# Attention with two query tiles per group of heads, and four banks for the last output tiles of each scan

**Trace summary.** One profiled execution on the slowest core, in us unless ns is written; L12 is line 12 of the kernel. 1 busy time (PEld: TensorE's weight loads), 2 busy tenths in 40 slices (PEclk: granted clock), 3 DMA queues, 4 the chain that ended last, 5 costly groups with the idle time before them and its releaser, 6 DMA issues. The chain is left out here.

```text
span 6798.0 us, 95011 instructions
## 1 busy us (share of the span) xinstructions
PE 5695.4 (84%) x34688; PEld 3658.7 (54%) x34688; DVE 4691.1 (69%) x5792; ACT 4237.0 (62%) x6305; POOL 2482.3 (37%) x1098
## 2 busy tenths in 40 slices
PE   6989999998798578999578888886999578888883
PEld 2437777775343443444466666663444366666661
DVE  2328888887422544554699999993444599999992
ACT  1217777776210433554699998982555599999990
POOL 0000000000000000000499999990000299999993
PEclk8999999999899789999799999998999799999996
DMA  5443333331422433333656565642433555556554
GB/s 197 149 138 80 77 81 73 81 74 66 162 98 104 157 141 121 146 143 130 180 145 160 158 161 154 167 137 102 148 139 127 159 156 155 152 156 158 155 143 178
DMA packets 608876, 918.78 MB, mean 135 GB/s; under 512 B 104984, under 2 KB 252568, under 8 KB 607908
## 3 DMA queue, kind: packets, MB, share of 16 engines
q1 hardware_dynamic: 596964, 887.49, 43.8%
q0 software_dynamic: 5120, 16.78, 0.7%
q10 hardware_dynamic: 6336, 8.52, 0.4%
HBM read 582.01 MB, written 330.59 MB: 134 GB/s over the span
## 5 line engine op out<-in xcount | busy, mean ns | idle before, releaser
L1605 POOL TENSOR_TENSOR scan_hC<-scan_h,scan_Crep 128x1024 f32<-128x1024 f32 x1024 | 2395.7, 2371 | 2662.3 <-DVE scan_h L1772 2634.7
L1716 ACT ACTIVATE scan_a<-scan_dt,scan_A 128x512 f32<-128x512 f32 x2048 | 1368.1, 697 | 90.9 <-DVE scan_h L1772 73.6
L1639 PE MATMUL scan_y<-ident,scan_hC 128*128 128x128 f32 x8192 | 1113.4, 279 | 299.7 <-POOL scan_hC L1605 294.3
L1639 PEld LDWEIGHTS scan_y<-ident,scan_hC 128*128 128x128 f32 x8192 | 903.5, 141 | 688.7 <-POOL scan_hC L1605 639.2
L1772 DVE TENSOR_TENSOR_SCAN scan_h<-scan_a,scan_carry,scan_h 128x512 f32<-128x512 f32 x1024 | 1216.9, 1261 | 19.3 <-ACT scan_a L1716 16.4
L1772 DVE TENSOR_TENSOR_SCAN scan_h<-scan_a,scan_h 128x512 f32<-128x512 f32 x1024 | 1155.5, 1200 | 57.8 <-ACT scan_a L1716 57.1
L1692 ACT COPY scan_h<-scan_drive 128x1024 f32<-128x1024 f32 x1024 | 1041.8, 1017 | 168.4 <-PE scan_drive L1627 155.8
L1627 PE MATMUL scan_drive<-scan_Bd,scan_dT 128*128 128x256 f32 x4096 | 749.7, 305 | 128.4 <-ACT scan_h L1692 76.3
L1627 PEld LDWEIGHTS scan_drive<-scan_Bd,scan_dT 128*128 128x128 f32 x4096 | 557.9, 192 | 180.7 <-issue 95.3
L787 DVE CUSTOM_DVE_ANT_0 att_sm<-att_S,att_mneg 128x1024 f32<-128x1024 f32 x512 | 622.1, 1215 | 19.7 <-POOL att_mneg L715 14.8
L843 ACT ACTIVATE att_pr<-att_sm,att_nmax 128x1024 f32<-128x1024 f32 x512 | 593.4, 1159 | 46.0 <-DVE att_nmax L787 45.2
(11 more groups left out here) (146 smaller groups left out, 5917.0 us busy)
## 6 DMA issues: line engine op xcount, KB each, us to landing
scan_dT<-scratch_dtuT SPq DMA_DIRECT2D x512, 256.0 KB, 5.6
scratch_dtuT<-ssmin_dT SPq DMA_DIRECT2D x128, 512.0 KB, 3.3
scan_Crep<-scratch_bc SPq DMA_DIRECT2D x64, 1024.0 KB, 9.8
att_q<-scratch_q_split SPq DMA_DIRECT2D x256, 128.0 KB, 4.6
att_k<-scratch_k_split SPq DMA_DIRECT2D x256, 128.0 KB, 4.8
scratch_uD<-ssmin_uD SPq DMA_DIRECT2D x64, 512.0 KB, 3.4
scratch_z<-ssmin_zt SPq DMA_DIRECT2D x128, 256.0 KB, 2.1
scratch_dt<-ssmin_dt SPq DMA_DIRECT2D x64, 512.0 KB, 2.6
```

Of the source, the lines that this page charges most:

```text
L1605: nc.gpsimd.tensor_tensor(hC[k % 2][:], of, Crep[:, 2 * p:2 * p + 2, :], ALU.mult).then_inc(s["scaled"].handle, 1)
L1639: last = nc.tensor.matmul(y[j][:, t, :], hC[k % 2][:, i, t * P:(t + 1) * P], ident[:], start=(p == 0 and i == 0 and t == 0), stop=False, i ...
L1716: nc.scalar.activation(a[(2 * k + i) % 3][:], dt[j][:], ACT.Exp, scale=A[:, m, 2 * p + i:2 * p + i + 1]).then_inc(s["decayed"].handle, 1)
```

**Timings so far.**

| | before |
|---|---|
| time, median of 3 runs | 6799.26 us (6796.62 to 6813.69) |
| profiled execution: its own time, span | 6799.88 us, 6798.0 us |
| busy share of the span: PE, DVE, ACT, POOL | 84%, 69%, 62%, 37% |
| attention, first and last start of the sums over keys | 515.5 and 1641.6 us |
| 790 to 1075 us: PE, DVE, ACT busy | 278.71, 244.66, 223.70 of 285 us, granted clock 1.00 |
| layer 2: last gate starts, last output tile's add starts | 4587.61 and 4659.3 us |
| layer 3: last gate starts, last output tile's multiply starts | 6647.71 and 6713.5 us |
| granted clock, 4560 to 4670 us and 6610 to 6720 us | 0.80 and 0.87 |

**Task.**

```python
# layer 0
att = jnp.einsum('bnhl,bmhl->bnmh', q, k) + (1.0 - mask) * -1000000.0
att = jax.nn.softmax(att, axis=2)
y = jnp.einsum('bnmh,bmhl->bnhl', att, v).reshape(Bx, Tx, Dx)
...
# layers 2 and 3
h = h * dA + (dt_t * u_t)[:, :, None] * B_t[:, None, :]      # the scan over time
y = jnp.einsum('bdn,bn->bd', h, C_t)
...
y = y * jax.nn.silu(z)
return jnp.einsum('bsd,ed->bse', y, out_proj_w)              # then gated, and added to x in layer 2
```

**Patch.** In attention a group is now eight units (four heads, two query tiles, the two tiles of one head in a row). `weigh` takes one key block at a time for both query tiles (256 columns), and two key blocks follow each other in every second unit. Copies, the transposes back and the division are done once per eight units on twice the width. In the scans the last eight blocks stay in on-chip memory (`gl`); the last four tiles are transposed through the halves of the drive bank, into `gTl`, and each is multiplied into a bank of its own (y0 and the three a).

```diff
-            def weigh(g, part):
-                c = g // TT
-                if part == 0:
-                    w(pe, "left_taken", HG * g + HG)
...
-                for m in range(2 * part, 2 * part + 2):
-                    for j in range(HG):
-                        last = nc.tensor.matmul(YT[DH * j:DH * j + DH, 0:P], v[c % 2][:, m, j, :],
-                                                pT[g % 2 * HG + j][:, m * P:(m + 1) * P], start=(m == 0), stop=(m == TT - 1))
+            def weigh(g, m):
+                c = g // (TT // 2)
+                if m == 0:
+                    w(pe, "left_taken", PAIRS * g + PAIRS)
...
+                for j in range(HG):
+                    last = nc.tensor.matmul(YT[DH * j:DH * j + DH, 0:2, :], v[c % 2][:, m, j, :],
+                                            pT[g % 2 * HG + j][:, :, m * P:(m + 1) * P], start=(m == 0), stop=(m == TT - 1))
...
-            for u in range(U + 7):
+            for u in range(U + PAIRS + 2):
                 if u + 3 < U:
                     scores(u + 3)
                 if u < U:
                     turn(u)
-                if u >= HG + 1 and (u - HG - 1) // HG < G:
-                    weigh((u - HG - 1) // HG, (u - HG - 1) % HG)
-                if u >= 10 and u % HG == 2:
-                    turn_back((u - 10) // HG)
+                if u >= PAIRS and u // PAIRS <= G and u % 2 == 1:
+                    weigh(u // PAIRS - 1, u % PAIRS - 1)
+                    weigh(u // PAIRS - 1, u % PAIRS)
+                if u >= 2 * PAIRS and u % PAIRS == 1:
+                    turn_back(u // PAIRS - 2)
...
             def take_left(u):
+                c, pair, j, second = place(u)
                 w(act, "turned", 2 * u + 1)
-                if u >= 2 * HG:
-                    w(act, "weighed", u // HG - 1)
-                nc.scalar.copy(pT[u % (2 * HG)][:, 0:HALF], TP[:, 0:HALF]).then_inc(s["left_taken"].handle, 1)
+                if u >= 2 * PAIRS:
+                    w(act, "weighed", u // PAIRS - 1)
+                nc.scalar.copy(pT[u // PAIRS % 2 * HG + j][:, second, 0:HALF], TP[:, 0:HALF]).then_inc(s["left_taken"].handle, 1)
...
-                if u >= 9 and u % HG == 1:
-                    copy_yt((u - 9) // HG)
+                if u >= 2 * PAIRS and u % PAIRS == 0:
+                    copy_yt(u // PAIRS - 2)
...
+            def turn_late(step):
+
+                j, part = step // 2, step % 2
+                tiles = (range(0, 4), range(4, IB - 1))[part]
+                w(pe, "gated", LAST + tiles[-1] + 1)
+                if step < 2:
+                    w(pe, "laid", UNITS_ALL)
+                else:
+                    w(pe, "last_copied", step - 1)
+                for m in tiles:
+                    last = nc.tensor.transpose(turn_bank[step % 2][:, m - 4 * part, :], gl[:, m, j, :], ident[:])
+                last.then_inc(s["last_turned"].handle, 1)
...
+            def product_late(j, some):
...
+                for m in some:
+                    last = nc.tensor.matmul(late[j], gTl[:, j, m, :], Wo[:, m, :], start=(m == 0), stop=(m == IB - 1))
...
+                if k == UNITS_ALL - 3:
+                    turn_late(0)
+                    turn_late(1)
+            most = range(IB - 1)
+            turn_late(2)
+            turn_late(3)
+            product_late(0, most)
+            turn_late(4)
+            turn_late(5)
+            product_late(1, most)
+            turn_late(6)
+            turn_late(7)
+            turn_last()
+            for j in range(2):
+                product_late(j, [IB - 1])
+            for j in range(2, 4):
+                product_late(j, range(IB))
...
-                nc.vector.tensor_tensor(zg[:], y[blk % 2][:], zg[:], ALU.mult).then_inc(s["gated"].handle, 1)
+                product = zg[:] if blk < LAST else gl[:, blk - LAST]
+                nc.vector.tensor_tensor(product, y[blk % 2][:], zg[:], ALU.mult).then_inc(s["gated"].handle, 1)
```

More of the change, by code:

```diff
@@ L637, in attention @@
         sm, nmax, pr = ring("sm", 2, [P, T]), ring("nmax", 2, [P, 1]), ring("pr", 2, [P, T])
[L638 to L641, removed]
+        psums = sb("psums", [P, 4, HG, 2])
+        pT = ring("pT", 2 * HG, [P, 2, T])
+        rden = sb("rden", [P, HG, 2])
+        yts = ring("yts", 2, [P, 2, P])
         y = ring("y", 2, [P, TT, D])
@@ L644, in attention @@
         TP = psum("TP", [P, T])
-        YT = psum("YT", [P, HALF])
-        Y = psum("Y", [P, HALF])
+        YT = psum("YT", [P, 4, P])
+        Y = psum("Y", [P, 4, P])
         kq_in = core.slot_in[0:8]
-        v_in, mask_in = ([core.count(f"att_{n}_in{j}") for j in range(2)] for n in ("v", "mask"))
+        v_in, mask_in = core.input_in[0:2], core.input_in[2:4]
         s = {n: core.count(n) for n in ("mneg_ready", "exped", "turned", "left_taken", "right_taken", "y_ready",
@@ L654, in attention @@
         U = B * H * TT
-        G = U // HG
+        PAIRS = 2 * HG
+        G = U // PAIRS
         PER_GROUP, PER_BATCH = HG * TT, H * TT
+        place = lambda u: (u // PER_GROUP, u % PER_GROUP // PAIRS, u % PAIRS // 2, u % 2)
         block = ctx.enter_context(nc.Block())
@@ L663, in load_kq @@
                 if c >= 2:
-                    w(sp, "scored", (c - 2) * PER_GROUP + HG * (TT - 1) + j + 1)
+                    w(sp, "scored", (c - 1) * PER_GROUP - PAIRS + 2 * j + 2)
                 for g in range(4):
@@ L674, in load_v @@
                 if c >= 2:
-                    w(sp, "weighed", (c - 1) * TT)
+                    w(sp, "weighed", (c - 1) * TT // 2)
                 sp.dma_start(v[c % 2][:], scr["v"][b].rearrange("(k p) (h e) -> p k h e", p=P, e=DH)[:, :, h:h + HG, :]
@@ L684, in store_y @@
             def store_y(b):
-                w(sp, "y_ready", (b + 1) * PER_BATCH // HG)
+                w(sp, "y_ready", (b + 1) * PER_BATCH // PAIRS)
                 sp.dma_start(scr["y"][b].rearrange("(k p) d -> p k d", p=P), y[b % 2][:]).then_inc(y_stored[b % 2].handle, 16)
@@ L720, in scores @@
             def scores(u):
-                c, t, j = u // PER_GROUP, u % PER_GROUP // HG, u % HG
-                slot = c % 2 * HG + j
+                c, pair, j, second = place(u)
+                slot, t = c % 2 * HG + j, 2 * pair + second
                 if t == 0:
@@ L740, in turn @@
                     last.then_inc(s["turned"].handle, 1)
-            def weigh(g, part):
-                c = g // TT
-                if part == 0:
-                    w(pe, "left_taken", HG * g + HG)
-                    if g % TT == 0:
+            def weigh(g, m):
+                c = g // (TT // 2)
+                if m == 0:
+                    w(pe, "left_taken", PAIRS * g + PAIRS)
+                    if g % (TT // 2) == 0:
                         pe.wait_ge(v_in[c % 2].handle, v_in[c % 2].at(16 * (c // 2 + 1)))
@@ L749, in weigh @@
                         w(pe, "yt_copied", g)
-                if part == 2:
-                    w(pe, "right_taken", HG * g + HG)
-                for m in range(2 * part, 2 * part + 2):
-                    for j in range(HG):
-                        last = nc.tensor.matmul(YT[DH * j:DH * j + DH, 0:P], v[c % 2][:, m, j, :],
-                                                pT[g % 2 * HG + j][:, m * P:(m + 1) * P], start=(m == 0), stop=(m == TT - 1))
-                if part == 3:
+                if m == TT // 2:
+                    w(pe, "right_taken", PAIRS * g + PAIRS)
+                for j in range(HG):
+                    last = nc.tensor.matmul(YT[DH * j:DH * j + DH, 0:2, :], v[c % 2][:, m, j, :],
+                                            pT[g % 2 * HG + j][:, :, m * P:(m + 1) * P], start=(m == 0), stop=(m == TT - 1))
+                if m == TT - 1:
                     last.then_inc(s["weighed"].handle, 1)
@@ L762, in turn_back @@
                     w(pe, "y_ready", g)
-                nc.tensor.transpose(Y[:, 0:P], yts[g % 2][:], ident[:]).then_inc(s["y_turned"].handle, 1)
+                for second in range(2):
+                    last = nc.tensor.transpose(Y[:, second, :], yts[g % 2][:, second, :], ident[:])
+                last.then_inc(s["y_turned"].handle, 1)
             scores(0)
@@ L790, in take_right @@
             def take_right(u):
+                c, pair, j, second = place(u)
                 w(dve, "turned", 2 * u + 2)
-                if u >= 2 * HG:
-                    w(dve, "weighed", u // HG - 1)
-                nc.vector.tensor_copy(pT[u % (2 * HG)][:, HALF:], TP[:, HALF:]).then_inc(s["right_taken"].handle, 1)
+                if u >= 2 * PAIRS:
+                    w(dve, "weighed", u // PAIRS - 1)
+                nc.vector.tensor_copy(pT[u // PAIRS % 2 * HG + j][:, second, HALF:], TP[:, HALF:]
+                                      ).then_inc(s["right_taken"].handle, 1)
             def take(g):
-                b, c, t = g // (HG * TT), g // TT % HG, g % TT
-                at = g % 4 * HG
+                b, c, pair = g // 16, g // 4 % HG, g % 4
```

(106 more changed lines are left out.)

**Estimate beforehand.** TensorE was taken to set attention's pace. Attention's 31 + 51 - 30, about 50 us, and the tails' 62 us (29 in layer 3, 33 in layer 2) made 112 us less: 6687 us, range 6650 to 6728 us.

**Outcome.** Run time went down by 2.5%.

The changed kernel takes 6637.06 us (median of 4 runs, 6629.23 to 6644.44) against 6801.68 us for the kernel before (4 runs): a ratio of 0.9753, interval 0.9742 to 0.9765, 165 us less. The forecast was 112 us less.

What follows compares the result with a forecast made beforehand.

Steps and rivals of the forecast that it cites:

- TensorE sets the pace of attention: Attention: TensorE was taken as the limit, busy 279 of 285 us, against VectorE 245 and ScalarE 224.
- Each fourth unit had been 0.40 us longer: Attention: copies wait 1.46 us for sums to free their buffer; removing the 0.40 us in four units gives 51 us.
- A pair of units takes 4.08 us where it took 4.20: Attention: a pair takes 1.56 + 2.52 us, which is 0.06 us a unit, 31 us over 512 units.
- the unit without sums: Attention: a unit of 2.10 us without its sums over keys should take about 1.56 us.
- The burst itself: Attention, sums over keys: sixteen passes of 256 columns load over about 0.8 us; the pair's other part is 2.52 us.
- the same columns go through half as many matmuls: Attention, sums over keys: the change streams the same columns with half as many matmuls; the pair's 31 us gain.
- ScalarE's copy of the sums: Attention: right behind a long burst once in eight units, 0.35 us and a little for wider copies, costing 30 us.
- The tails: Scans, last gate to last output multiply: 36 to 38 us; gains 29 us in layer 3, 33 in layer 2.
- The way to slower: Attention: single banks and two-deep rings cannot bridge a burst; 256 pairs lose 120 us, ending near 6857; slower had 0.02.

Runs made afterwards that it cites:

- the new attention as it is: The changed kernel's attention put into the kernel before, with the old scans: 6712.29 us against 6807.05, ratio 0.9866.

**Why the prediction was too small.**

The kernel became 165 us faster (6637 against 6802 us), 112 us were forecast. The causes, by share: about 94 us come from attention, of which about 51 us are a stall that went and about 58 us are half as many trips of TensorE into and out of the sums over keys, less about 22 us for a new stall and the wider transposes back, plus about 8 us at the start; 65 us come from the tails of the two scans, from the last gate to the last output tile. Below, a unit is one tile of 128 queries of one head, and a pair is two units, after the change one without sums and one with a burst of them.

1. TensorE sets the pace of attention. Right. It had 279 of 285 us busy before and 282 after, and what was taken off its stream in a unit came off the length of attention.

2. Each fourth unit had been 0.40 us longer, because the copies out of the transposes waited for the sums to free their buffers; now the buffers come free before they are wanted: 51 us. Right. With only a third set of buffers added to the old kernel, which takes the same wait away, it took 53 us less by the medians and 46 us less in attention's length in the profile, and the units of 2.50 us were gone.

3. A pair of units takes 4.08 us where it took 4.20, 31 us in all. This step failed; it is the term that was mis-sized. The pair takes 3.97 to 3.98 us, and 256 x 0.225 us are 58 us. What was wrong was the unit without sums, put at 1.56 us and measured at 1.33. The forecast listed three parts for the sums of a unit, 0.17 us of idle time ahead, 0.38 us of loads and 0.20 us of idle time before the next scores' load (it put them all between 1303.54 and 1304.11, but the 0.17 us lie ahead of that stretch). Its 1.56 us are 2.10 less the first two alone; without all three it is 1.35. So the way into the sums was counted and the way back was not: the 0.20 us stayed in the unit that has no sums, where the trace shows no idle time before the scores' load. The burst itself was forecast well: its next scores' load starts 1.00 us after its start, as 0.8 us of loads and 0.20 us behind them, though the parts were 0.59 and 0.41. (The unit with the burst takes 2.64 us, 0.12 more than forecast. By the times, its transposes wait for the copy out of their only bank.)
   What a trip costs shows when one with twice the work is set beside one with the single work. From the first load of the sums to the next scores' load it is 0.57 us for two key blocks of one query tile and 1.00 us for twice that, so 0.43 us are the work and 0.14 us are paid once, with the 0.17 us ahead 0.31 us a trip. 256 trips fewer are 79 us, of which the later transposes take some 0.085 us a pair back, 22 us: 58 us.
   The forecast's words for this term, that the same columns go through half as many matmuls, do not name the cause either. With two query tiles and 256 columns but a block of sums in every unit, a unit took 2.10 us, as before the change. That kernel lies 58 us above the one that has bursts and the copy of the sums one unit later (6748 and 6690 us, medians of two series; neither has a stall by that copy), and 36 us above the new attention as it is. With the old single query tile and 128 columns but bursts in every second unit, the kernel took 82 us less than before. The schedule carries nearly all of it.

4. ScalarE's copy of the sums stands behind a burst once in eight units and costs 0.35 us and a little, 30 us. Right in kind, too large: the pair with it takes 4.44 us against 3.98, 0.17 us of that for the two transposes back that replaced two single ones of 0.06, so 0.29 us and 0.05 us per eight units, 22 us. Moving only this copy one unit later took 19 us off attention's length, 22 us by the medians.

5. Left out: the start of attention. Two query tiles of a head follow each other, so nine units pass before the first sums, where five did, in nearly the same time, as the arriving heads set the pace there: 28.6 us from the first scores to the first sums for units 0 to 9, 28.0 us for units 0 to 5. Four units of 2.05 us are 8 us. This is the least certain term, since the same stretch took 28.0 to 30.6 us in three kernels with the old attention's start.

   The sum of attention per eight units: 2 x 8.87 = 17.74 us before (five loads of scores from 1302.01 to 1310.88), 16.37 us after (1311.67 to 1328.04); 64 x 1.37 = 88 us, and 8 us of the start are 96, for 94 measured. Forecast were 51 + 31 - 30 = 52. Of the 42 us missing, the pair accounts for 27, the copy for 8 and the start for about 8.

6. The tails: 36 to 38 us each in layers 2 and 3 in place of 72 and 66, 62 us. Right: 36.8 and 36.1 us, 65 us together. (For layer 2 the forecast took 33 us; its own sum, 71.7 less 36 to 38, gives 34 to 36, and 34.9 was measured.) Ten passes at 4.46 us were the right price, as TensorE hardly stands in the tail any more (1.8 of 36.7 us, where it was 20.3 of 66.7). Before, it stood over 3 us for each tile's second half, and the first passes after that could run at a granted clock of 0.50 (1.2 GHz), five of them in 4.40 us, and the next at 1.00 (2.4 GHz), as these windows of the kernel before show (window, length, busy us and counts of PE, PEld, DVE, ACT, POOL, then PEclk, DMA share, GB/s):

```profile
6673.20:6677.60 4.40, 4.40 (x5) 1.80 (x6) 0.00 (x0) 0.00 (x0) 0.00 (x0) 0.50 0.20 60
6678.20:6682.00 3.80, 3.80 (x10) 1.71 (x9) 0.00 (x0) 0.00 (x0) 0.00 (x0) 1.00 0.00 0
```

   The new scans alone took 80 us less by the medians (64 to 86), 74 in the profile. The part over the tails' 65 us is within what the same stages differ by between kernels that share their code. How much of the tails is due to the banks, and how much to the blocks that stay on chip, was not separated.

7. The way to slower, in which ScalarE and VectorE run dry in every pair and the pair takes 4.9 us: not seen, four pairs take 16.37 us. The transposes wait 0.27 us for their bank in each pair, and the pair still gained.

**What to carry to other kernels.**

Where a stream alternates between matmuls through all of TensorE's columns and matmuls in groups of 32, count the trips from one to the other. Price a trip by its length with once and with twice the work, and not by the idle time beside it alone: that was 0.37 us with 128 columns and 0.58 us with 256, and the unit took 2.10 us both times. Doing the small part in fewer, longer bursts pays as long as the other engines' queues bridge the burst. When a unit is costed without one of its parts, look at a place in the trace where its neighbours follow each other directly, and do not keep an idle time that belonged to the part taken out. Ask of every buffer when its last reader is done relative to the first wait for it: one more set of buffers shows the price of such a wait in a single run.

**What the runs showed of the hardware.**

- The idle time of TensorE's weight loads before a load for all 128 columns was 0.20 us behind matmuls of 128 columns in groups of 32, 0.41 us behind those of 256, and none behind transposes in all columns; before the first load of 32 columns it was 0.17 us in all kernels. The two sizes are one behaviour: the load behind the sums starts 0.07 to 0.08 us before their last matmul ends by the profile (ends are modelled), whatever their width. The kernel before has it at 1304.11, and the sums end at 1303.54 + 0.64 = 1304.18:

```profile
1303.54 0.64 PE L754 MATMUL att_YT<-att_pT,att_v 128*32 128x128 f32 x16
```

  After the change it is 1307.69 against 1306.70 + 1.07 = 1307.77, and with 128 columns in bursts 1306.70 against 1305.69 + 1.08 = 1306.77. So the idle time is what the matmuls outlast their loads by, less those 0.07 to 0.08 us. Behind transposes in all columns the next load starts 0.27 us before they end (1305.05 against 1305.32). Why the load behind the sums comes later is not shown by these runs. The Trainium skill says that loads run under matmuls in flight only where the row groups differ (TensorE: Matmul & The Clock Gate, Part 3, The mechanism). The late load behind the sums, which use all rows, fits that; the loads behind the transposes do not, nor do those of the output products, which start while matmuls through all rows run without a break (ten passes in 4.46 us from 6514.57, loads from 6515.00 on). Here the measurement decides: the row groups alone do not settle when a load can start.
- Idle time named "issue" can be a wait. The 0.27 us before the transposes' load at 1305.62 end 0.11 us after ScalarE's copy out of the transposes' bank (1304.92 + 0.59 = 1305.51). That the bank causes it is read from the times and from the kernel's wait for that copy; no run gave the transposes a second one.
- Stages whose code is the same differed from kernel to kernel: the stretch from layer 2's last output tile to layer 3's took 2050.9 to 2058.4 us in six profiled kernels.
